# Building the input triangles a step ahead in a recurrent scan on one core: what a new order on three engines does to the time

## The chip, the cores and the metric

The kernel runs on 1 core of one Trainium2 chip. The metric is the device time of one execution in microseconds (us), less is better. Engines are named as the profile names them: PE is TensorE, DVE is VectorE, ACT is ScalarE, POOL is GpSimd, SP is SyncE, whose queue issues the transfers.

## The reference

The reference is a chain of four blocks on an input of 8 sequences of 128 positions with 128 channels: a recurrent layer, a latent attention, a gated linear recurrence, and 6 layers of windowed attention with a feed-forward block. Only the first is touched here:

```python
N, T, D, H = (64, 64, 128, 128)        # names of the block's own setup; here 8 sequences, 128 steps, 128 channels
xw = jnp.einsum('ntd,dh->nth', x, Wx) + b
def step(prev_h, xw_t):
    next_h = jnp.tanh(xw_t + prev_h @ Wh)
    return (next_h, next_h)
_, hs = jax.lax.scan(step, h0, jnp.swapaxes(xw, 0, 1))
```

A step needs the state of the step before it, so the 128 steps form one chain. The input term of a step does not depend on the state.

## The kernel before

The recurrent layer is computed in a way that keeps the rounding of a sequential sum. For each of the 8 sequences (two halves of 4) and each output channel, the running sums over the 128 input channels are formed first (the "guess"), and then what each addition rounds away (the "rest") is collected and added. So one step is a good deal of 128x512 work, for the state (names with h) and for the input (names with x):

- A **triangle** (L639, POOL) multiplies an upper triangular mask by the 4 sequences' values, 128x512. `tri[0]` (tile qT) is that of the state, `tri[1]` (tile kT) that of the input. For the state, DVE makes sequences 0 and 1 (L1094), ACT 2 and 3 (`triangle_mid`, L786), POOL 4 to 7. A matmul with the weights turns it into running sums: `sums_h` (L1495), `sums_x` (L1481).
- `offset_h` and `less_offset_h` (L1486, L1491, PE) are matmuls of one row that write a constant into the two guess banks of the state before `sums_h` adds to them, and take it off afterwards.
- `take_sums_x` (L793, L795, ACT) copies the input's sums out, `place_sums_x` (L646, L648, POOL) places them in `adds` (tile qkv_w), and `rests_x` (L1505, L1476, PE) computes the input's rests with diagonals that SP brings from memory (tile diag_x, L530). `place_rests_x` (L815, ACT) copies them into `adds`.
- `copy_guess_h` (L801), `less_guess_of_h` (L805) and `place_minus_h` (L810), all ACT, and `difference_h` (L1105, L1106, DVE) do the same for the state. `diagonal` (L653, POOL) and `lower_h` (L781, ACT) make its diagonals, and PE multiplies them (L1476, L1546).
- DVE folds everything: `fold_x(half)` (L1112) reduces a half of `adds`, `fold_h(half)` (L1116) reduces that and the state's banks, and then `tanh()` and `open_step` (L1093 to L1098) give the next state, `h_now`.

Each engine runs its own loop over the 128 steps, in its own written order, and waits on counting semaphores; DVE's loop has 4 steps in its body, the others 1 (SP 4). Every engine takes its instructions in that order. The order around the change, for one step: DVE does `fold_x(0)`, `difference_h(0)`, `fold_x(1)`, `fold_h(0)`, `fold_h(1)`, `tanh`, `open_step`. `fold_h(half)` waits for PE's state rests of the half and for `place_minus_h(half)`. PE does the state's sums, the state's rests, then for each half `sums_x` and `offset_h`, then `rests_x` of both halves. `sums_x(half)` waits for the input triangle and for `fold_h(half)` of the same step, whose bank it writes over. What PE does for the input in one step is for the next step.

Banks and tiles that tie the order: the input's triangle tile is single, so the next triangle can be written only when `sums_x` has read the last. The guess banks of the state (1 and 4) are free once the state's folds are done.

Of the kernel before, what the change touches and what calls it, by code (L numbers as in the profile page):

```python
# [24 lines left out]
T = 128  # L25
D = 128
# [34 lines left out]
REST_BANKS_H, GUESS_BANKS_H, MINUS_BANKS_H = (0, 3), (1, 4), (2, 5)  # L61
# [54 lines left out]
def program(nc, A, out):  # L116
    ctx = ExitStack()
    with ctx:
        def sb(name, shape, dt=F32):
            return ctx.enter_context(nc.sbuf_tensor(name, shape, dt))  # L120

        def sem(name):
            return ctx.enter_context(nc.semaphore(name))

        bank = ctx.enter_context(nc.psum_tensor("bank", [P, 8, BANK], F32))
# [43 lines left out]
        xT = sb("xT", [D, T + 2, NB])  # L169
# [74 lines left out]
        offset16 = sb("offset16", [1, 2 * D + BANK], BF16)  # L244
# [82 lines left out]
        tri_x = sem("tri_x")  # L327
# [5 lines left out]
        sum_ready = [sem("sum_h"), sem("sum_x")]  # L333
# [108 lines left out]
        def value(eng, x):  # L442
            return x if isinstance(x, int) else eng.snap(x)
# [138 lines left out]
        def _(pool):  # L582
# [54 lines left out]
            def triangle(n, src, half, done):  # L637
                rows = slice(4 * half, 4 * half + 4)
                pool.tensor_tensor(tri[n][:, rows, :], upto[:].unsqueeze(1).to_broadcast([P, 4, D]),  # L639
                                   src[:, rows].unsqueeze(2).to_broadcast([P, 4, D]), ALU.mult).then_inc(done, 1)  # L640

            def place_sums_x(half, count):
                rows = slice(4 * half, 4 * half + 4)
                src = guess_x[:, rows, 1:]
                pool.wait_ge(guessed, count)
                pool.tensor_tensor(adds[:, rows, :, 1], src,  # L646
                                   offset[:, 0:1].unsqueeze(2).to_broadcast([P, 4, D]), ALU.add)
                pool.tensor_scalar(adds[:, rows, 0:D - 1, 2], src[:, :, 0:D - 1], -1.0, OFFSET, ALU.mult, ALU.add).then_inc(  # L648
                    sum_placed_x, 1)
# [6 lines left out]
            def at_step(m):  # L656
                return xT[:, bass.ds(m, 1), :].rearrange("p a n -> p (a n)")
# [5 lines left out]
                triangle(1, xT[:, 0, :], half, tri_x)  # L663
            place_sums_x(0, 1)
            place_sums_x(1, 2)
            with pool.Fori(0, T) as t:
                this, two = value(pool, t + 1), value(pool, 2 * t)
                counts = [value(pool, two + n) for n in (1, 2, 3, 4)]
                pool.wait_ge(h_static, this)
                triangle(0, h_now[:], 1, tri_h_second)  # L670
                pool.wait_ge(split_h, this)
                diagonal(0, 0, 0, part[:, 0, 0:4], diag_upper_h)
                diagonal(0, 1, 0, part[:, 1, 0:4], diag_lower_h[0])
                diagonal(0, 0, 1, part[:, 0, 4:8], diag_upper_h)
                pool.tensor_copy(hT[:, :, bass.ds(value(pool, t + HT_AT), 1)].rearrange("p n a -> p (n a)"), h_now[:]).then_inc(h_ready, 1)
                later = at_step(this)
                for half in range(2):
                    pool.wait_ge(sum_ready[1], counts[half])
                    triangle(1, later, half, tri_x)
                pool.wait_ge(x_scanned, this)  # L680
                place_sums_x(0, counts[2])
                place_sums_x(1, counts[3])
# [88 lines left out]
        def _(act):  # L771
# [12 lines left out]
            def triangle_mid():  # L784
                for n in (2, 3):
                    ins = act.activation(tri[0][:, n, :], upto[:], ACT.Copy, scale=h_now[:, n:n + 1])  # L786
                ins.then_inc(tri_h_mid, 1)
# [25 lines left out]
            def place_rests_x(half, count):  # L813
                act.wait_ge(rest_ready[1], count)
                act.copy(adds[:, 4 * half:4 * half + 4, :, 0],  # L815
                         bank[:, REST_BANKS_X[half], :].rearrange("p (n i) -> p n i", i=D)).then_inc(rest_placed_x, 1)
# [5 lines left out]
            for half in range(2):  # L822
                take_sums_x(half, half + 1)
            place_rests_x(0, 1)
            with act.Fori(0, T) as t:
                this, two = value(act, t + 1), value(act, 2 * t)
                counts = [value(act, two + n) for n in (1, 2, 3, 4)]
                act.wait_ge(h_static, this)
                triangle_mid()
                place_rests_x(1, counts[1])  # L830
                copy_guess_h(0, counts[0])
                act.wait_ge(split_h, this)
                lower_h(4)
                copy_guess_h(1, counts[1])
                act.wait_ge(rest_placed_x, counts[1])
                less_guess_of_h()
                act.wait_ge(diff_ready, this)
                act.wait_ge(x_folded, this)
                place_minus_h(0)
                lower_h(6)  # L840
                act.wait_ge(x_scanned, this)
                place_minus_h(1)
                act.wait_ge(sum_placed_x, counts[1])
                act.wait_ge(rest_placed_x, counts[1])
                take_sums_x(0, counts[2])
                take_sums_x(1, counts[3])
                act.wait_ge(x_scanned, this)
                place_rests_x(0, counts[2])
            place_rests_x(1, 2 * T + 2)


            def latent(i, par, new, mid, old, ahead):
# [609 lines left out]
        def _(pe):  # L1462
# [18 lines left out]
                pe.matmul(bank[:, SUM_BANKS_X[half], :], wx[:], tri[1][:, 4 * half:4 * half + 4, :].rearrange("p n k -> p (n k)"),  # L1481
                          start=True, stop=True).then_inc(sum_ready[1], 1)

            def offset_h(half):

                pe.matmul(bank[:, GUESS_BANKS_H[half], :], offset16[:, 0:D], offset16[:, 2 * D:], start=True, stop=True,  # L1486
                          skip_group_check=True)

            def less_offset_h(half):

# [8 lines left out]
            def rests_x(half, count, landed):  # L1499
                a, b = 4 * half, 4 * half + 4  # L1500
                at = bank[:, REST_BANKS_X[half], :]
                rows = at.rearrange("p (n k) -> p n k", k=D)
                pe.wait_ge(guessed, count)
                pe.wait_ge(less_guess, count)
                pe.matmul(rows, eye[:], guess_x[:, a:b, 0:D], start=False, stop=True, skip_group_check=True)  # L1505
                pe.wait_ge(diag_x_ready[half], landed)
                for d in range(2):
                    for w in range(2):
                        ins = times(at, 1, w, d, a, b)
                ins.then_inc(rest_ready[1], 1)  # L1510
# [11 lines left out]
            sums_x(1, 2)  # L1522
            rests_x(0, 1, 16)
            rests_x(1, 2, 16)
            for half in range(2):
                offset_h(half)
            with pe.Fori(0, T) as t:
                this, two = value(pe, t + 1), value(pe, 2 * t)
                counts = [value(pe, two + n) for n in (1, 2, 3, 4)]
                landed = value(pe, 16 * t + 32)  # L1530
                pe.wait_ge(tri_h_first, this)
                sums_h(0, 0, 2)
                pe.wait_ge(tri_h_mid, this)
                sums_h(0, 2, 4)
                less_offset_h(0).then_inc(sum_ready[0], 1)
                pe.wait_ge(tri_h_second, this)
                sums_h(1, 4, 8)
                less_offset_h(1).then_inc(sum_ready[0], 1)

                for half in range(2):  # L1540
                    if half == 0:
                        pe.wait_ge(diff_ready, this)
                    else:
                        pe.wait_ge(guess_copied, counts[1])
                        pe.wait_ge(less_guess_h, this)
                        pe.matmul(bank_rows(REST_BANKS_H[1])[:, :, 1:], eye[:], guess_h[:, 4:8, 0:D - 1], start=False,  # L1546
                                  stop=True, skip_group_check=True)
                    for d, made, count in ((0, diag_upper_h, counts[half]), (1, diag_lower_h[half], (this, counts[1])[half])):
                        pe.wait_ge(made, count)
                        for w in range(2):  # L1550
                            ins = times(bank[:, REST_BANKS_H[half], :], 0, w, d, 4 * half, 4 * half + 4)
                    ins.then_inc(rest_ready[0], 1)
                for half in range(2):
                    pe.wait_ge(h_folded, counts[half])
                    sums_x(half, counts[2 + half])
                    offset_h(half)
                for half in range(2):
                    rests_x(half, counts[2 + half], landed)

            def transposed(dst, src, cols, n, done):  # L1560

# [125 lines left out]
            for half in range(2):  # L1687
                for b in range(4):
                    ins = pe.matmul(bank[:, half, b * D:(b + 1) * D], gate_c[:, 4 * half + b, :], wo2[:],
                                    start=True, stop=True)  # L1690
# [211 lines left out]
```

## Time and profile before

| | |
|---|---|
| time before, median of 3 runs | 2922.42 us (2922.38 to 2923.27) |
| the profiled execution's own time | 2922.38 us |
| its span in the profile | 2920.2 us |
| instructions | 51256 |
| the scan of 128 steps | from about 36 to about 1760 us of the span |
| TensorE clock granted, mean | 0.987 |

The span is the stretch from the first to the last instruction that the profiler recorded; the execution's own time is 2.2 us longer. A wait in the profile is idle time of an engine just before an instruction, put down to what released it. "Issue" is time in which an engine waited for nothing that the profile shows. In a timeline one row can stand for several equal instructions: its duration then runs from the start of the first to the end of the last.

### The profile page before, as it was taken

The page shows a single profiled execution, that of the slowest core. Times are in us where ns is not written, and L with a number is a line of the kernel's source. Part 1 is how long each engine was busy: PE and PEld are TensorE (multiplying, and loading weights), DVE is VectorE, ACT ScalarE, POOL GpSimd, SP SyncE. Part 2 cuts the span into 40 slices and gives each one's busy share as a digit, 9 for nine tenths or more (in the row PEclk, how much of TensorE's full clock was granted, in tenths as well). Part 3 has the DMA queues.
Part 4 walks back from the last instruction along what each step waited for, and adds up shares of the span by engine and source line. Part 5 has one row for each costly group of instructions (what it writes and reads, how often), then busy time and mean ns, then how long its engine had stood idle before and what let it go on. Part 6 is the DMA issues. An engine that isn't in the chain of part 4 may idle for free.

```text
span 2920.2 us, 51256 instructions
## 1 busy us (share of the span) xinstructions
PE 2677.8 (92%) x12721; PEld 1510.0 (52%) x12721; DVE 2643.7 (91%) x7086; ACT 1986.0 (68%) x4426; POOL 2213.5 (76%) x2416
## 2 busy tenths in 40 slices
PE   5999999999999999999999997868999999999997
PEld 2444444444444444444444445646666766667665
DVE  3999999999999999999999996648999999999996
ACT  2666666666666666666666663448888888888886
POOL 5777777777777777777777772029999999999994
PEclk9999999999999999999999999989999999999998
DMA  5343433334333333434333343000010101000000
GB/s 140 75 80 77 80 79 80 80 74 81 77 80 79 80 80 74 82 75 80 79 80 80 74 81 110 1 1 1 1 42 0 42 0 42 0 23 18 0 0 8
DMA packets 368013, 163.07 MB, mean 56 GB/s; under 512 B 285158, under 2 KB 298220, under 8 KB 367212
## 3 DMA queue, kind: packets, MB, share of 16 engines
q1 hardware_dynamic: 367980, 162.65, 25.9%
q8 instruction: 19, 0.31, 0.0%
q14 instruction: 14, 0.11, 0.0%
HBM read 156.81 MB, written 5.80 MB: 56 GB/s over the span
## 4 chain that ended last, share of the span: by engine, by line
DVE 49%; issue 19%; POOL 16%; PE 9%; ACT 3%; DMA 1%; POOLq 1%; SPq 1%; DVEq 0%; ACTq 0%
DVE bank L1116 15%; DVE bank L1112 9%; POOL qk L717 8%; PE bank L1495 4%; DVE sq L1085 3%; DVE bank L1085 3%; POOL rs L726 3%; DVE fix_trace L1182 3%; POOL qk L732 2%; DVE sq L1174 2%; ACT qkv_w L801 2%; DVE qT L1094 1%; POOL rs L725 1%; DVE q_seq L1085 1%; DVE bank L1195 1%
## 5 line engine op out<-in xcount | busy, mean ns | idle before, releaser
L646 POOL TENSOR_TENSOR qkv_w<-b,offset 128x512 f32<-128x512 f32 x258 | 269.1, 1043 | 356.6 <-ACT b L793 346.3
L1112 DVE TENSOR_REDUCE bank<-qkv_w 128x4 f32<-128x1536 f32 x256 | 449.4, 1755 | 51.3 <-ACT qkv_w L815 33.9
L1116 DVE TENSOR_REDUCE bank<-bank 128x4 f32<-128x1536 f32 x256 | 438.7, 1760 | 2.4
L793 ACT ACTIVATE b<-bank,offset 128x512 f32<-128x512 f32 x258 | 177.3, 687 | 348.7 <-PE bank L1481 348.7
L1476 PE MATMUL bank<-diag_x,w_part 128*128 128x512 f32 x1032 | 386.7, 496 | 12.4 <-DMA diag_x<-diag_ring 12.4
L653 POOL TENSOR_TENSOR diag_h<-eye,part 128x512 fp32r<-128x512 f32 x384 | 388.5, 1039 | 0.0
L726 POOL TENSOR_TENSOR rs<-rs,halfs 128x8 f32<-128x8 f32 x192 | 366.1, 1907 | 16.0
L1476 PE MATMUL bank<-diag_h,w_part 128*128 128x512 f32 x1024 | 342.7, 456 | 32.2 <-DVE bank L1106 32.2
L1481 PE MATMUL bank<-kT,wx 128*128 128x512 f32 x516 | 290.0, 644 | 74.0 <-DVE bank L1116 74.0
L815 ACT COPY qkv_w<-bank 128x512 f32<-128x512 f32 x258 | 219.5, 851 | 160.8 <-PE bank L1476 160.8
L1718 PE MATMUL bank<-qkv_w,xsT 128*128 (+1 forms) x576 | 309.5, 620 | 10.0 <-DVE rot_s L1331 7.7
L1495 PE MATMUL bank<-qT,wh 128*128 128x256 f32 (+1 forms) x768 | 289.0, 485 | 10.3
L1476 PEld LDWEIGHTS bank<-diag_x,w_part 128*128 128x128 f32 x1032 | 195.7, 190 | 160.7 <-issue 122.9
L1505 PE MATMUL bank<-b,eye 128*128 128x512 f32 x516 | 277.7, 620 | 0.2 <-ACT bank L795 0.2
L717 POOL TENSOR_TENSOR qk<-rot_c,rot_s 128x512 f32<-128x512 f32 x192 | 245.2, 1277 | 25.9 <-DVE rot_s L1331 25.9
L639 POOL TENSOR_TENSOR kT<-upto,xT 128x512 f32<-128x512 f32 x258 | 262.9, 1040 | 0.0
L1476 PEld LDWEIGHTS bank<-diag_h,w_part 128*128 128x128 f32 x1024 | 182.8, 188 | 152.1 <-issue 129.9
L648 POOL TENSOR_SCALAR qkv_w<-b 128x508 f32<-128x508 f32 x258 | 230.8, 894 | 17.5
L732 POOL TENSOR_TENSOR qk<-qk,rs 128x512 f32<-128x512 f32 x192 | 200.1, 1042 | 15.0
L801 ACT COPY qkv_w<-bank 128x512 f32<-128x512 f32 x256 | 150.0, 586 | 76.6 <-PE bank L1491 76.6
L639 POOL TENSOR_TENSOR qT<-upto,h_now 128x512 f32<-128x512 f32 x128 | 133.0, 1039 | 81.9 <-DVE h_now L1093 81.8
L781 ACT ACTIVATE diag_h<-eye,part 128x128 fp32r<-128x128 f32 x512 | 176.8, 397 | 0.0
(236 smaller groups left out, 6307.8 us busy)
## 6 DMA issues: line engine op xcount, KB each, us to landing
diag_x<-diag_ring SPq DMA_DIRECT2D x259, 512.0 KB, 6.3
qkv_w<-in_L_ffn_Wqkv SPq DMA_DIRECT2D x6, 1536.0 KB
diag_ring<-X SPq DMA_DIRECT2D x264, 4.0 KB, 5.3
diag_ring<-o_fin SPq DMA_DIRECT2D x8, 512.0 KB, 7.9
o_w<-in_L_ffn_Wo SPq DMA_DIRECT2D x6, 512.0 KB
w<-in_L_ffn_W SPq DMA_DIRECT2D x6, 341.0 KB
b<-in_L_ffn_b SPq DMA_DIRECT2D x6, 341.0 KB
w<-in_L_ffn_W SPq DMA_DIRECT2D x6, 128.0 KB
```

Source lines behind the costliest of these rows:

```text
L639: pool.tensor_tensor(tri[n][:, rows, :], upto[:].unsqueeze(1).to_broadcast([P, 4, D]), src[:, rows].unsqueeze(2).to_broadcast([P, 4, D]), ...
L646: pool.tensor_tensor(adds[:, rows, :, 1], src, offset[:, 0:1].unsqueeze(2).to_broadcast([P, 4, D]), ALU.add)
L653: pool.tensor_tensor(diag[n][:, d, rows, :], eye[:].unsqueeze(1).to_broadcast([P, 4, D]), values.unsqueeze(2).to_broadcast([P, 4, D]), ALU ...
L717: pool.tensor_tensor(o, c_, s_[:, :, ::-1, :], ALU.add).then_inc(rot_sum, 1)
L726: link(pool.tensor_tensor(rs[:, c, :], rs[:, c, :], halfs[:, 0:8], ALU.pow), rs_ready, eight + (2 * c + 2))
L1112: return dve.tensor_reduce(minus_h[half][:, :, D - 1], chain[:, rows, :], AX_X, ALU.add)
L1116: return dve.tensor_reduce(pre[:, 4 * half:4 * half + 4], links_h[half], mybir.AxisListType.XY, ALU.add)
L1476: return pe.matmul(dst, w_part[:, n, w], diag[n][:, d, a:b, :].rearrange("p n k -> p (n k)"), start=False, stop=True, skip_group_check=True)
L1481: pe.matmul(bank[:, SUM_BANKS_X[half], :], wx[:], tri[1][:, 4 * half:4 * half + 4, :].rearrange("p n k -> p (n k)"), start=True, stop=True ...
L1495: return pe.matmul(bank[:, GUESS_BANKS_H[half], (a - 4 * half) * D:(b - 4 * half) * D], wh[:], tri[0][:, a:b, :].rearrange("p n k -> p (n ...
L1505: pe.matmul(rows, eye[:], guess_x[:, a:b, 0:D], start=False, stop=True, skip_group_check=True)
L1718: pe.matmul(bank[:, c % 2, :], xsT[:, par, :], w[:, at:at + BANK], start=True, stop=True).then_inc(qkv_ready, 1)
```

## The change

Three engines get a new order within the scan's step; no engine computes anything else than before, but for two triangles that POOL makes ahead of the loop (and two that it makes past the end, which replace two that were already past it).

- POOL makes the input triangle one step further ahead. For it, it now waits inside the step for both `sums_x` of the same step, and only after that does it place the input's sums.
- ACT places the rests of half 1 at the end of the step, right behind those of half 0, instead of in the following step between `triangle_mid` and `copy_guess_h(0)`.
- PE writes the constant of both guess banks after `rests_x`, instead of one behind each `sums_x`.

```diff
             place_sums_x(0, 1)
             place_sums_x(1, 2)
+            for half in range(2):
+                triangle(1, xT[:, 1, :], half, tri_x)
             with pool.Fori(0, T) as t:
...
-                later = at_step(this)
+                later = at_step(value(pool, t + 2))
                 for half in range(2):
-                    pool.wait_ge(sum_ready[1], counts[half])
+                    pool.wait_ge(sum_ready[1], counts[2 + half])
                     triangle(1, later, half, tri_x)
                 pool.wait_ge(x_scanned, this)
                 place_sums_x(0, counts[2])
...
             place_rests_x(0, 1)
+            place_rests_x(1, 2)
             with act.Fori(0, T) as t:
...
                 triangle_mid()
-                place_rests_x(1, counts[1])
                 copy_guess_h(0, counts[0])
...
                 place_rests_x(0, counts[2])
-            place_rests_x(1, 2 * T + 2)
+                place_rests_x(1, counts[3])
...
-            def offset_h(half):
-
-                pe.matmul(bank[:, GUESS_BANKS_H[half], :], offset16[:, 0:D], offset16[:, 2 * D:], start=True, stop=True,
-                          skip_group_check=True)
+            def offset_h():
+
+                for which in GUESS_BANKS_H:
+                    pe.matmul(bank[:, which, :], offset16[:, 0:D], offset16[:, 2 * D:], start=True, stop=True,
+                              skip_group_check=True)
...
-            for half in range(2):
-                offset_h(half)
+            offset_h()
...
                     sums_x(half, counts[2 + half])
-                    offset_h(half)
                 for half in range(2):
                     rests_x(half, counts[2 + half], landed)
+                offset_h()
```

## Rows read from the trace of the kernel before

**Rows 1.** The page: busy time of each engine, and DMA issues with their landing.
```profile
PE 2677.8 (92%) x12721; PEld 1510.0 (52%) x12721; DVE 2643.7 (91%) x7086; ACT 1986.0 (68%) x4426; POOL 2213.5 (76%) x2416
...
diag_x<-diag_ring SPq DMA_DIRECT2D x259, 512.0 KB, 6.3
```
**Rows 2.** Busy time by stretches: length, PE, PEld, DVE, ACT, POOL, clock, DMA.
```profile
160.00:1680.00 1520.00, 1416.61 (x4071) 656.88 (x4069) 1473.35 (x4860) 970.90 (x1922) 1134.67 (x1244) 1.00 0.39 79
```
**Rows 3.** All waits of DVE from 79 to 1760 us.
```profile
DVE bank L1112 <- issue: 16.6, 31, 0.6
```
**Rows 4.** The chain of waits, over two steps and the next state: start, us, what.
```profile
804.06 0.17 DVE h_now L1093
...
807.03 0.16 DVE bank L1105
...
817.64 0.17 DVE h_now L1093
...
818.19 1.13 PE bank L1495 x4
...
819.68 0.59 ACT qkv_w L801
...
820.30 0.06 DVE bank L1105
...
822.74 1.59 DVE bank L1116
...
831.04 0.17 DVE h_now L1093
```
**Rows 5.** Timeline of ACT, 816 to 824 us.
```profile
816.43 0.86 ACT L815 COPY qkv_w<-bank 128x512 f32<-128x512 f32 x1 [1.13 <-PE bank L1476]
817.85 0.69 ACT L786 ACTIVATE qT<-upto,h_now 128x128 f32<-128x128 f32 x2 [0.56 <-DVE h_now L1093]
818.44 0.84 ACT L815 COPY qkv_w<-bank 128x512 f32<-128x512 f32 x1
...
822.05 0.56 ACT L810 ACTIVATE bank<-bank 128x508 f32<-128x508 f32 x1
```
**Rows 6.** Timeline of PE, 811 to 824 us (the row of 818.73 from a narrower window).
```profile
812.90 1.12 PE L1481 MATMUL bank<-kT,wx 128*128 128x512 f32 x2 [0.23 <-DVE bank L1116]
813.96 0.39 PE L1486 MATMUL bank<-offset 1*128 1x512 bf16 x1
814.27 1.12 PE L1505 MATMUL bank<-b,eye 128*128 128x512 f32 x2
...
816.63 1.50 PE L1476 MATMUL bank<-diag_x,w_part 128*128 128x512 f32 x4
...
818.73 0.59 PE L1495 MATMUL bank<-qT,wh 128*128 128x256 f32 x2
...
819.57 1.12 PE L1495 MATMUL bank<-qT,wh 128*128 128x512 f32 x2
...
822.80 1.48 PE L1476 MATMUL bank<-diag_h,w_part 128*128 128x512 f32 x4
```
**Rows 7.** Timeline of POOL, 813 to 824 us.
```profile
813.16 1.04 POOL L646 TENSOR_TENSOR qkv_w<-b,offset 128x512 f32<-128x512 f32 x1 [2.69 <-ACT b L793]
...
816.36 0.90 POOL L648 TENSOR_SCALAR qkv_w<-b 128x508 f32<-128x508 f32 x1
817.89 1.04 POOL L639 TENSOR_TENSOR qT<-upto,h_now 128x512 f32<-128x512 f32 x1 [0.64 <-DVE h_now L1093]
818.89 3.04 POOL L653 TENSOR_TENSOR diag_h<-eye,part 128x512 fp32r<-128x512 f32 x3
...
822.02 2.04 POOL L639 TENSOR_TENSOR kT<-upto,xT 128x512 f32<-128x512 f32 x2
```
**Rows 8.** Waits ahead of PE's input sums, 811 to 826 us.
```profile
PEld bank L1481 <- POOL kT L639: 1.6, 2, 0.8
```
**Rows 9.** Timeline of DVE, 818 us: its first fold of the step.
```profile
818.42 1.76 DVE L1112 TENSOR_REDUCE bank<-qkv_w 128x4 f32<-128x1536 f32 x1
```

## The prediction

> **What bounds the kernel now.** I read the page first: PE is busy 92% and DVE 91% of the span [rows 1], which names two candidates and decides nothing. The busy time by stretches, read for the scan alone, does: DVE is busy 1473 of 1520 us there, 97%, with PE at 93% and ACT and POOL at 64% and 75% [rows 2]. DVE's waits come next. In 1681 us of the scan it sat idle 16.6 us by the profile, 31 times, once in each turn of its loop [rows 3]. So DVE nearly always has work, and what can still matter is who hands it that work.
>
> The chain of waits shows that. I take two neighbouring steps and measure from h_now, the copy of the new state. The step from 804.06 contains DVE's loop turn and lasts 13.58 us, the one from 817.64 has none and lasts 13.40 us [rows 4]. One in four has the turn, so the mean is 13.445 us, and 128 of them are 1721 us of 2922. In the turn step DVE reaches L1105 at +2.97 from its own earlier work. In the other step the chain leaves DVE: h_now, PE's state sums (818.19), the copy L801 on ACT (819.68 to 820.27), and only then L1105 at 820.30, +2.66 [rows 4]. So in three steps of four a path over PE and ACT ends last ahead of L1105, and any delay on it is paid. In the fourth it has 0.31 us to spare. From the first L1116 on, DVE runs through: 8.30 us to the next h_now (822.74 to 831.04) [rows 4].
>
> The starts on the other engines after h_now (817.64) are the ones to look at. ACT's triangle_mid starts at +0.21, after an idle 0.56; POOL's state triangle at +0.25, after an idle 0.64 [rows 5, 7]. Those idle times are the slack of ACT's and POOL's ends of step.
>
> **Where the removed waits stood.** The input triangles are what the diff moves. The profile puts an idle weight load ahead of L1481 down to POOL's triangle, 1.6 us in two steps [rows 8]. The times say otherwise: the triangles of 822.02 are both done at 824.06 [rows 7], and the same matmul of the other half, at 812.90, starts on a DVE fold [rows 6]. The folds free the banks that these sums overwrite; a triangle ready a step earlier lets PE start nothing earlier. Worth: 0. Nor does the copy that ACT sheds from between triangle_mid and L801 bring anything: L801 came 0.40 us after ACT was free, on PE (818.44 + 0.84 = 819.28 against 819.68) [rows 4, 5].
>
> **PE's constants.** L1486 sat between 813.96 and 814.27, where the next matmul started [rows 6]. Moved away, it lets rests_x start and end 0.31 us earlier. The other L1486 sat in a wait for a fold and gives nothing. Behind rests_x the two cost 0.62 us, starting from where 816.63 + 1.50 = 818.13 was less the 0.31: 817.82, and the first state sums at about 818.4 instead of 818.19 [rows 6]. That is 0.2 us late, on the first pair only; below, the second pair waits for something later, so it counts 0. Were that cover gone it would cost 0.2.
>
> **ACT's copy at the end of the step.** place_rests_x(1) needs the end of rests_x(1): 817.82, and the last time such a copy started 0.1 us behind its matmul (816.43 against 816.33), so 817.92, +0.28 [rows 5, 6]. It is issued ahead of triangle_mid now, and ACT takes instructions in order. A copy lasts 0.84 and its follower starts about 0.1 before its end, as 818.44 does against 817.85 + 0.69 = 818.54 [rows 5]. So triangle_mid runs from +1.02 (818.66) to 819.35, where it ran from 817.85 to 818.54. The second pair of state sums, at 818.73 now, starts at 819.40: 0.67 later [rows 5, 6]. Its slack of 0.19 is in that number. Behind it on ACT wait copy_guess_h(0) and all the state's copies; behind it on PE L1491. L801 ends at 820.94, L1105 starts at 820.97 (+3.33), and the first L1116, 2.44 us behind it as now, at 823.41, +5.77 [rows 4]. The bounds of this term: below, the copy hides as it does now, 0; above, the full slot plus the wait for PE without the 0.31, 0.67 + 0.31 = 0.98. I take 0.67, since each piece has its row. The Trainium skill (ScalarE: Activation LUTs, section "What ACT_TABLE_LOAD costs") puts an ACTIVATE with immediate operands at 186 ns plus 0.833 ns an element, with 93 ns of overlap: an estimate of 0.52 us a slot for 512 elements, which would make this term 0.45. The row has 0.84 us for this copy, which writes with a stride, so the row is used.
>
> **POOL's triangles in the wait.** They now wait for both sums_x. The second ends at 812.90 + 1.12 = 814.02 [rows 6], -3.62 from the next h_now, and this distance stays, because both hang on the same DVE fold. Then one triangle (1.02, half of 2.04) and the four placements, 813.16 to 816.36 + 0.90 = 817.26, 4.10 us [rows 7]. With 0.07 for the start, that ends at -3.62 + 0.07 + 1.02 + 4.10 = +1.57. It ended at -0.38. The state triangle starts at +1.61 instead of +0.25 and ends at +2.65. PE's sums of half 1, now at 819.57 = +1.93, start at +2.71: 0.78 later [rows 6, 7]. From there the spacings of now lead over L801 and L805 to place_minus_h(0), which ends at 822.05 + 0.56 = 822.61 [rows 5], +4.97 now and +5.75 then, so the first L1116 could start at +5.79. Bounds: below, 0 if other work were later still; above, the whole shift of 1.36 us. POOL's diagonals come 1.36 later too: the first two end at about +4.66 against a need near +4.7 (PE's half 0 waits for L1106), the third at +5.7 against PE's half 1 near +5.8 (now 822.80, +5.16, plus 0.67) [rows 6, 7]. They just fit.
>
> **The sum.** The two delays are parallel, not added: +5.77 over ACT, +5.79 over POOL. The first L1116 is at +5.79, and with 8.30 behind it a step lasts 14.09 us, with DVE's loop turn or without, since that turn is covered by the new wait. That is 0.69 more than 13.40 and 0.51 more than 13.58, on average 0.645. The input's transfers do not matter: one lands in 6.3 us and has most of a step [rows 1]. The two triangles ahead of the loop (2 us, once) are left out. So 128 x 0.645 = 83 us on the profiled execution's 2922.38 (2.2 us more than its span), which is the median of the runs to 0.04 us: 3005 us, 2.8% more.
>
> **Rivals.** Every one changes the 0.645. *The diagonals decide (A).* If POOL's later diagonals reach PE after they are needed, the whole 1.36 comes through at the state rests less what the fold hides; their margin is only 0.1 us. Halfway, 1.0 us a step, gives 2922 + 128 = 3050 us. For it: the margins; against: PE needs each of them only after its predecessor. *ACT and POOL are absorbed in part (B).* If the copy takes a shorter slot, or POOL's placements follow closer than they do now, 0.35 a step remains, about half: 2967 us. *No change (C):* both delays fit into the idle 0.56 and 0.64 after all, 2922 us. It needs rests_x(1) to end 0.7 us earlier than the 0.31 brings, for which I see nothing. *Faster (D), the other side:* the path to L801 gets shorter, as ACT is rid of the copy ahead of it. It decides if L801 starts when ACT is free, not when PE is. Then the three steps in four lose their wait of about 0.12 us ahead of L1105 (the first fold ends at 818.42 + 1.76 = 820.18, L1105 starts at 820.30 [rows 4, 9]): 96 x 0.12 = 12 us, 2911 us. The PE row of 819.57 and the idle 0.40 speak against it.
>
> **Chances.** Forecast 0.62, A 0.14, B 0.14, C 0.04, D 0.06. The forecast's own range is 2985 to 3025. The range for 8 in 10 reaches into A and B: 2962 to 3045. This kernel's measurement can tell about 0.2% from no change. Slower by over 0.2%: 0.90, within 0.2% 0.04, faster 0.06.
>
> **What would show it.** In the profile after: steps of 14.1 us without a difference between those with DVE's loop turn and those without; ACT's L815 twice in a row, and L786 starting 1.0 us after h_now, not 0.2; POOL without idle time ahead of its state triangle, which starts 1.6 us after h_now; DVE with new waits, about 0.7 us a step, ahead of L1105 (for ACT's L801) or the first L1116 (for L810); DVE's busy time unchanged. L1481 still starts on DVE's fold. I am wrong if ACT's copy of half 1 ends before h_now, if DVE's instructions themselves get longer or shorter where POOL's work now lies beside others, or if PE stalls on the diagonals.

## The result and the profile after

The changed kernel took 3118.55 us in the median of 4 runs (3103.71 to 3172.81), against 2922.85 us (2922.38 to 2924.66) before: 1.064 times, 95% interval 1.058 to 1.070. The ratio is of the fast runs alone, so without that of 3172.81, which lies over 1.5% above the fastest; the median has it in. The prediction was 3005 us, with a range of 2962 to 3045. The direction was right, the size was not: the loss is 196 us (187 by the ratio), not 83.

Six executions of the changed kernel have their mean granted TensorE clock on record, and they spread along it: 3091.48 us at 0.961, 3099.99 at 0.958, 3104.95 and 3103.71 at 0.956, 3132.15 at 0.946, 3172.81 at 0.931. The granted clock has two levels, 1.2 and 2.4 GHz, so the time at the lower one is twice the missing share of the span. From 3091.48 to 3132.15 it grows from 241 to 338 us, and the time by 41 us: 0.42 us for each us at the lower clock. Drawn back to the 0.987 of before (76 us, all outside the steady scan), 3091.48 becomes about 3022 us, an estimate. So the clock is a suspect for about half of the loss before any experiment.

The first lines of the changed kernel's page, with the same columns as [rows 1], and its row of the clock granted in 40 equal slices, in tenths (9 is 90% or more). Before, this row has nines through the whole scan:

```profile
span 3089.3 us, 51130 instructions
PE 2769.1 (90%) x12721; PEld 1526.5 (49%) x12721; DVE 2652.7 (86%) x7086; ACT 1981.7 (64%) x4426; POOL 2224.6 (72%) x2418
PEclk9999988999999999999999999998999999999998
```

The busy time by stretches, the same stretch as [rows 2]: the third last number is the clock, 0.95 and not 1.00.

```profile
160.00:1680.00 1520.00, 1362.32 (x3697) 610.54 (x3696) 1346.17 (x4428) 877.32 (x1745) 1036.83 (x1131) 0.95 0.35 71
```

All waits of DVE from 79 to 1900 us, which is the same part of the scan as in [rows 3]. Each row names what DVE waited for, the sum, how often and the longest:

```profile
DVE bank L1118 <- PE bank L1478: 71.3, 46, 2.0
DVE bank L1107 <- ACT qkv_w L803: 51.4, 93, 0.6
DVE bank L1118 <- ACT bank L812: 42.4, 90, 0.5
DVE bank L1114 <- ACT qkv_w L817: 16.6, 31, 0.6
```

The lines moved by two: L1118, L1107 and L1114 were L1116, L1105 and L1112. The first three rows are new, together 165 us, and the profiled execution is 169 us longer than before. DVE's work is nearly what it was (2652.7 us against 2643.7); nearly all of the loss is DVE waiting. The fourth row is the idle time of DVE's loop turn, as before (16.6 us, 31 times), only put down to ACT now. Two rows are waits for ACT, the two paths of the prediction. The first is one that it does not have: in 46 steps DVE waited for PE's state rests.

The chain of waits shows both kinds of step. The first block is part of a step with h_now at 804.73, the second of the next one, with h_now at 819.02. Times with a plus sign are from h_now:

```profile
804.37 1.04 POOL qkv_w L646
805.41 0.07 issue
805.48 0.11 POOL qkv_w L648
805.59 0.82 issue
...
806.45 1.05 POOL qT L639
...
807.54 1.13 PE bank L1498 x2
808.67 0.33 PE bank L1494
...
809.51 0.59 ACT bank L807
810.10 0.49 ACT bank L812
...
810.71 1.60 DVE bank L1118
```

```profile
821.83 1.89 PE bank L1498 x2
823.73 0.54 PE bank L1494
824.26 1.71 PE bank L1478 x4
...
826.04 1.74 DVE bank L1118
```

The first is the forecast path: POOL's placements (the "issue" of 0.82 is the rest of L648, of 0.89 us), its state triangle, PE's sums of half 1, ACT's copies, the fold. The fold starts at +5.98 and the step lasts 14.29 us. In the second the same two matmuls take 1.89 us, not 1.13, the chain stays on PE, the fold starts at +7.02, and the next h_now is at 834.47: 15.45 us.

The busy time of PE in short stretches of both steps (the first two rows are the step without the fall), with its instructions and the granted clock behind it:

```profile
805.20:806.70 1.50, 1.26 (x5) 1.00 1.10 222
806.70:807.50 0.80, 0.46 (x2) 1.00 0.55 4
...
819.50:820.30 0.80, 0.70 (x2) 1.00 0.94 300
820.30:821.80 1.50, 1.02 (x3) 1.00 0.91 61
821.80:824.10 2.30, 2.27 (x3) 0.55 0.48 37
824.10:826.00 1.90, 1.90 (x6) 0.64 0.72 232
```

In the 2.3 us before the fall PE was busy 1.72. Then the clock is at 1.2 GHz, not 2.4, for most of 4.2 us. The step before has the same 1.72 us of work in the same place (805.20 to 807.50) and no fall, so this figure does not tell the two apart.

The steps taken one by one say what the clock costs. From 107 to 1894 us, 88 steps passed at the full clock, and each lasted 14.26 to 14.31 us. The 33 that met the lower clock lasted 15.41 to 17.10 us, 1.75 us more on average, 58 us together.

### The profile page after: what moved, and what is told of

Its sections match the earlier page's. It is cut to its first block, busy times and chain, and to the rows that moved or that the text cites. A ratio compares the mean times of both kernels' runs of the same rounds, so it can differ in the third digit from the quotient of the medians.

```text
span 3089.3 us, 51130 instructions
## 1 busy us (share of the span) xinstructions
PE 2769.1 (90%) x12721; PEld 1526.5 (49%) x12721; DVE 2652.7 (86%) x7086; ACT 1981.7 (64%) x4426; POOL 2224.6 (72%) x2418
## 4 chain that ended last, share of the span: by engine, by line
POOL 33%; issue 22%; PE 21%; DVE 15%; ACT 4%; POOLq 2%; DMA 1%; SPq 1%; DVEq 0%; ACTq 0%
DVE bank L1118 13%; POOL qkv_w L646 9%; POOL qk L719 7%; PE bank L1498 5%; PE bank L1483 5%; POOL qT L639 4%; POOL qkv_w L648 4%; PE bank L1478 3%; POOL rs L728 3%; POOL kT L639 2%; POOL qk L734 2%; ACT bank L807 2%; PE bank L1494 2%; ACT bank L812 1%; POOL rs L727 1%
## 5 line engine op out<-in xcount | busy, mean ns | idle before, releaser
L639 POOL TENSOR_TENSOR kT<-upto,xT 128x512 f32<-128x512 f32 x260 | 270.7, 1042 | 572.2 <-PE bank L1483 572.1
L1118 DVE TENSOR_REDUCE bank<-bank 128x4 f32<-128x1536 f32 x256 | 442.6, 1762 | 115.4 <-PE bank L1478 71.3
L1114 DVE TENSOR_REDUCE bank<-qkv_w 128x4 f32<-128x1536 f32 x256 | 449.4, 1756 | 48.8 <-ACT qkv_w L817 48.1
L1498 PE MATMUL bank<-qT,wh 128*128 128x256 f32 (+1 forms) x768 | 348.4, 537 | 78.5 <-POOL qT L639 48.2
L1478 PE MATMUL bank<-diag_h,w_part 128*128 128x512 f32 x1024 | 393.0, 504 | 0.2 <-DVE bank L1108 0.2
L1478 PEld LDWEIGHTS bank<-diag_h,w_part 128*128 128x128 f32 x1024 | 197.2, 211 | 152.2 <-issue 81.4
L1508 PE MATMUL bank<-b,eye 128*128 128x512 f32 x516 | 264.3, 594 | 0.6 <-ACT bank L797 0.6
L648 POOL TENSOR_SCALAR qkv_w<-b 128x508 f32<-128x508 f32 x258 | 229.1, 888 | 17.4
L1498 PEld LDWEIGHTS bank<-qT,wh 128*128 128x128 f32 x768 | 116.9, 192 | 231.2 <-POOL qT L639 85.8
L1483 PEld LDWEIGHTS bank<-kT,wx 128*128 128x128 f32 x516 | 78.3, 188 | 274.7 <-issue 273.7
```

Of the source, the lines that this page charges most:

```text
L1114: return dve.tensor_reduce(minus_h[half][:, :, D - 1], chain[:, rows, :], AX_X, ALU.add)
L1118: return dve.tensor_reduce(pre[:, 4 * half:4 * half + 4], links_h[half], mybir.AxisListType.XY, ALU.add)
L1478: return pe.matmul(dst, w_part[:, n, w], diag[n][:, d, a:b, :].rearrange("p n k -> p (n k)"), start=False, stop=True, skip_group_check=True)
L1498: return pe.matmul(bank[:, GUESS_BANKS_H[half], (a - 4 * half) * D:(b - 4 * half) * D], wh[:], tri[0][:, a:b, :].rearrange("p n k -> p (n ...
```

## The experiments

All kernels compute the full output. Times are medians; ratios are to the kernel before, measured together with each. The clock given is the mean over the span, 0.987 for the kernel before. In the kernels with POOL's part the lines stand two or more further down. A theory is stated in the expectation that names it first.

**Each part alone.** The kernel before with POOL's edits of the diff:

```diff
+            for half in range(2):
+                triangle(1, xT[:, 1, :], half, tri_x)
...
-                later = at_step(this)
+                later = at_step(value(pool, t + 2))
...
-                    pool.wait_ge(sum_ready[1], counts[half])
+                    pool.wait_ge(sum_ready[1], counts[2 + half])
```

> The kernel before with POOL's part alone: input triangles a step further ahead, behind the waits for both input sums. Theory 1 (POOL's late state triangle sets the step, 14.29 us against 13.45 at full clock, and the rest of the loss is PE at the lower of its two clocks in some steps): 3030 us from the step alone, and 3030 to 3120 us with the falls of the clock, which show as a mean granted clock of 0.94 to 0.98. Theory 2 (the clock falls because PE's constants left a gap ahead of the second input sum): about 3030 us, clock 0.987 as before. Theory 3 (ACT's order carries the loss): 2922 to 2960 us.

Measured: 3030.38 us (3027.15 to 3032.83), 1.037 [1.035, 1.039], clock 0.987. The step's length came out as theory 1 has it (14.29 us), but the clock did not fall: the second half of theory 1 needs more than POOL's part. Its timeline has the POOL path: h_now at 805.08, the state triangle at +1.72, PE's wait for it, and the fold at 811.06, +5.98 as in the changed kernel. Its row of the scan comes first:

```profile
160.00:1680.00 1520.00, 1362.41 (x3831) 608.06 (x3831) 1389.21 (x4578) 914.19 (x1809) 1073.36 (x1172) 1.00 0.36 74
...
805.08 0.17 DVE L1095 COPY h_now<-bank 128x8 f32<-128x8 f32 x1
...
806.80 1.04 POOL L639 TENSOR_TENSOR qT<-upto,h_now 128x512 f32<-128x512 f32 x1
...
807.89 1.12 PE L1497 MATMUL bank<-qT,wh 128*128 128x512 f32 x2 [0.81 <-POOL qT L639]
...
811.06 3.43 DVE L1118 TENSOR_REDUCE bank<-bank 128x4 f32<-128x1536 f32 x2 [0.90 <-ACT bank L812]
```

The kernel before with ACT's edit alone:

```diff
+            place_rests_x(1, 2)
...
                 triangle_mid()
-                place_rests_x(1, counts[1])
...
                 place_rests_x(0, counts[2])
-            place_rests_x(1, 2 * T + 2)
+                place_rests_x(1, counts[3])
```

> The kernel before with ACT's part alone: the rests of half 1 copied at the end of the step. Without PE's part the input rests end 0.5 us later than in the changed kernel, so triangle_mid should start near +1.3 us after h_now and the second pair of state sums 0.95 us later than before. Theory 1 and 3: a step of about 14.3 us, 3030 us, more if the clock falls. If ACT's copy hides after all: 2922 us.

Measured: 3037.62 us (3036.81 to 3039.13), 1.039 [1.038, 1.041], clock 0.987. Here h_now is at 809.73; ACT's copy runs until 811.10 and PE waits 0.68 us for triangle_mid, and DVE 1.06 us for the copy L801:

```profile
810.23 0.87 ACT L815 COPY qkv_w<-bank 128x512 f32<-128x512 f32 x1 [0.88 <-PE bank L1476]
810.92 0.68 ACT L786 ACTIVATE qT<-upto,h_now 128x128 f32<-128x128 f32 x2
...
811.65 0.70 PE L1495 MATMUL bank<-qT,wh 128*128 128x256 f32 x2 [0.68 <-ACT qT L786]
...
813.33 0.17 DVE L1105 TENSOR_SCALAR bank<-qkv_w 128x4 f32<-128x4 f32 x1 [1.06 <-ACT qkv_w L801]
```

The kernel before with PE's edit alone:

```diff
                     sums_x(half, counts[2 + half])
-                    offset_h(half)
                 for half in range(2):
                     rests_x(half, counts[2 + half], landed)
+                for half in range(2):
+                    offset_h(half)
```

> The kernel before with PE's part alone: both constants written behind the input rests. Theory 1: no change, 2916 to 2930 us, clock 0.987. Theory 2: the gap ahead of the second input sum (0.54 us in the changed kernel, 0.23 before) lets the clock fall, mean clock under 0.98 and at least 2950 us.

Measured: 2922.77 us (2920.29 to 2924.96), 1.000 [0.999, 1.001], clock 0.987. The constants' place alone costs and brings nothing. Theory 2 as it was stated is out.

**POOL's part undone.** The changed kernel with the edits of the first diff reversed:

```diff
-            for half in range(2):
-                triangle(1, xT[:, 1, :], half, tri_x)
...
-                later = at_step(value(pool, t + 2))
+                later = at_step(this)
...
-                    pool.wait_ge(sum_ready[1], counts[2 + half])
+                    pool.wait_ge(sum_ready[1], counts[half])
```

> The changed kernel with POOL's part undone (ACT's and PE's parts stay). Theory 1: the second pair of state sums is 0.33 us late as in the changed kernel, which the steps without DVE's loop turn pay: about 13.7 us a step, 2950 to 2960 us, clock near 0.987. Theory 3: 3090 to 3120 us. Theory 2: 2955 us plus the falls of the clock, mean clock under 0.98.

Measured: 2971.96 us (2969.75 to 2973.57), 1.016 [1.015, 1.018], clock 0.986. The clock does not fall. ACT's and PE's parts together cost 49 us, 12 more than the upper end expected, as the steps with DVE's loop turn pay too: 13.83 us with the turn and 13.84 without, against 13.59 and 13.40 before (medians). Theory 3 is out. PE's part, worth nothing alone, takes 66 us off ACT's (3038 to 2972), since the rests end earlier for ACT's copy: it starts with h_now (810.94), where with ACT's part alone it starts 0.50 us behind it (810.23 against 809.73).

**Pairs with POOL.** The changed kernel with ACT's diff reversed:

```diff
-            place_rests_x(1, 2)
...
                 triangle_mid()
+                place_rests_x(1, counts[1])
...
-                place_rests_x(1, counts[3])
+            place_rests_x(1, 2 * T + 2)
```

> The changed kernel with ACT's part undone (POOL's and PE's parts stay). Neither POOL alone, ACT alone, PE alone nor ACT with PE made the clock fall, so it takes POOL's part with another. Theory P (POOL's wait and the gap of 0.54 us that PE's moved constants leave ahead of the second input sum, together): the clock falls here too, 3070 to 3130 us, mean clock 0.93 to 0.975. Theory A (it takes ACT's part, which splits PE's wait in two): 3030 us, clock 0.987.

Measured: 3106.96 us (3103.06 to 3110.72), 1.062 [1.061, 1.064], clock 0.954. The clock falls as in the changed kernel. POOL's and PE's parts do it together, each alone does not; ACT's part is not needed. PE's waits for POOL's triangle are at most 0.9 us here and with POOL's part alone, where the clock held: the wait is not enough.

The changed kernel with PE's diff reversed (`offset_h` takes the half again, which is left out here):

```diff
...
                     sums_x(half, counts[2 + half])
+                    offset_h(half)
                 for half in range(2):
                     rests_x(half, counts[2 + half], landed)
-                offset_h()
```

> The changed kernel with PE's part undone (POOL's and ACT's parts stay). Theory P: no falls of the clock; POOL's delay (3030 us alone) and ACT's (3038 us alone) lie side by side and do not add: 3035 to 3050 us, clock 0.987. Theory A: 3080 us or more, clock under 0.975. If the delays added: about 3145 us.

Measured: 3035.72 us (3034.65 to 3043.88), 1.038 [1.036, 1.040], clock 0.985 in the profiled execution, and 1.00 through the scan. POOL's delay (107 us alone) and ACT's (115) lie side by side: together they cost 111 us, not 222.

**Filling PE's waits.** If the lower clock is what costs the rest, work in PE's waits might hold it. The changed kernel with one more constant ahead of the wait for POOL's triangle, the same one-row matmul as the kernel's own:

```diff
+                pe.matmul(bank[:, GUESS_BANKS_H[1], :], offset16[:, 0:D], offset16[:, 2 * D:], start=True, stop=True,
+                          skip_group_check=True)
                 pe.wait_ge(tri_h_second, this)
```

> The changed kernel with one more constant written into the second guess bank (0.3 us of PE work whose result is the same) while PE waits for POOL's state triangle, a wait of 0.38 us. Nothing on the chain gets shorter. If all of the loss beyond 3030 us is the lower clock, and the clock falls for PE's waits: 3028 to 3040 us, clock 0.987. If something else costs the 88 us: 3100 us or more.

Measured: 3123.17 us (3083.09 to 3176.69, 5 runs), 1.069 [1.067, 1.071], clock 0.964 in the profiled execution. The clock was not held. And the same behind the first input sum, where the kernel before had it:

```diff
                     sums_x(half, counts[2 + half])
+                    if half == 0:
+                        pe.matmul(bank[:, GUESS_BANKS_H[0], :], offset16[:, 0:D], offset16[:, 2 * D:], start=True, stop=True,
+                                  skip_group_check=True)
```

> The changed kernel with one more constant written into the first guess bank behind the first input sum, where the kernel before had one: PE's gap ahead of the second input sum goes from 0.54 to 0.23 us, its waits for POOL and ACT stay. If either wait, filled, is enough to hold the clock: 3028 to 3040 us, clock 0.987, as for the filling at POOL's wait. If only the wait for POOL matters: the clock still falls, over 3060 us.

Measured: 3122.70 us (3098.61 to 3154.54), 1.064 [1.059, 1.070], clock 0.951. It was not held here either, so filling a wait with a one-row matmul does not hold the clock. What is left of theory P is only that it takes POOL's and PE's parts together; the gap ahead of the second input sum, back at 0.23 us here, is not the cause.

**Other matmuls for the constants.** The next kernel leaves PE's order, the number of its instructions and the changed kernel's waits as they are, and writes the two constants with a 128-row matmul (identity times a bf16 tile that holds the constant):

```diff
...
+        twelve = sb("twelve", [P, BANK], BF16)
...
+            pool.memset(twelve[:], OFFSET)
...
                 for which in GUESS_BANKS_H:
-                    pe.matmul(bank[:, which, :], offset16[:, 0:D], offset16[:, 2 * D:], start=True, stop=True,
+                    pe.matmul(bank[:, which, :], eye16[:], twelve[:], start=True, stop=True,
                               skip_group_check=True)
```

> The changed kernel with its two constants at the end of the step written by a matmul of 128 rows (identity times a tile of the constant, the same result in the same bank) instead of one row; number, place and length of PE's instructions stay. Adding one-row matmuls into PE's waits had not raised the clock. Theory K (the clock falls for how PE is used around the state sums, and a one-row matmul counts for little in it): the clock rises, fully held it is 0.985 and 3028 to 3040 us. Theory L (it falls only for PE's waits, whatever fills the rest): as the changed kernel, 3090 to 3170 us, clock 0.93 to 0.96.

Measured: 3028.32 us (3026.60 to 3029.75), 1.036 [1.034, 1.037], clock 0.987. That is 90 us less than the changed kernel, with nothing on the chain shorter. Every step lasts about 14.28 us, as long as the full-clock steps of the changed kernel. The profiled execution of the changed kernel took 3091.48 us, 63 more than this, and its 33 steps at the lower clock lost 58 us. Its row of the scan, its PE timeline around the state sums, and DVE's waits in the scan from 160 to 1680 us:

```profile
160.00:1680.00 1520.00, 1351.84 (x3835) 599.50 (x3834) 1392.87 (x4581) 909.55 (x1810) 1073.39 (x1173) 1.00 0.36 74
```

```profile
805.55 0.61 PE L1491 MATMUL bank<-twelve,eye 128*128 128x512 bf16 x2
806.29 0.70 PE L1500 MATMUL bank<-qT,wh 128*128 128x256 f32 x2
807.20 0.70 PE L1500 MATMUL bank<-qT,wh 128*128 128x256 f32 x2 [0.21 <-ACT qT L790]
807.83 0.39 PE L1496 MATMUL bank<-offset 1*128 1x512 bf16 x1
808.55 1.13 PE L1500 MATMUL bank<-qT,wh 128*128 128x512 f32 x2 [0.34 <-POOL qT L641]
```

```profile
DVE bank L1120 <- ACT bank L814: 48.4, 106, 0.5
DVE bank L1109 <- ACT qkv_w L805: 44.5, 80, 0.6
DVE bank L1116 <- ACT qkv_w L819: 14.5, 27, 0.5
```

The clock is 1.00, the waits of PE are still there (0.21 and 0.34 us), and DVE's waits for PE's rests are gone. The two waits for ACT stay, 92.9 us in 106 steps, 0.88 us each. A matmul of 128 rows also loads weights of 128 rows and reads other data; which of these holds the clock is not told apart.

The changed kernel with a 128-row matmul in the wait for POOL, where the one-row one had not helped (the lines for the tile `twelve` are left out):

```diff
...
+                pe.matmul(bank[:, GUESS_BANKS_H[1], :], eye16[:], twelve[:], start=True, stop=True, skip_group_check=True)
                 pe.wait_ge(tri_h_second, this)
```

> The changed kernel with one constant matmul of 128 rows added while PE waits for POOL's state triangle (the one-row filling of the same place gave 3123 us). Theory K: clock up, 3028 to 3050 us if fully held. Theory L: the wait is filled as it was by the one-row matmul, so again about 3120 us.

Measured: 3029.54 us (3027.89 to 3031.84), 1.036 [1.035, 1.038], clock 0.988. The clock was held. In its place the one-row matmul gave 3123 us. The 128-row one closes PE's wait for POOL's triangle, of which the one-row one leaves up to 0.2 us; so this pair alone does not separate the rows from the closed wait. The kernel ahead of it, which keeps both waits and held the clock, shows that closing them is not needed.

The changed kernel with the (one-row) constants between the input's sums and rests:

```diff
                     sums_x(half, counts[2 + half])
+                offset_h()
                 for half in range(2):
                     rests_x(half, counts[2 + half], landed)
-                offset_h()
```

> The changed kernel with the two constants written behind both input sums and ahead of the input rests, so that the rests end later and full matmuls lie closer to the state sums; the amount of PE work is that of the changed kernel. If the place of the work is what lets the clock fall: clock 0.985, 3030 to 3050 us, with the rests ending about 0.6 us later and the state triangle of POOL still the last. If the total of PE's idle time in a step is what counts: the clock falls as in the changed kernel, over 3080 us.

Measured: 3065.74 us (3065.39 to 3068.89), 1.049 [1.047, 1.050], clock 0.985. The clock holds, with the same amount of one-row work in another place. PE's waits changed with it: it now waits up to 0.9 us for ACT's `triangle_mid` and not for POOL. PE is busy 1316 us of the 1520, less than in any other kernel here, and the clock is 1.00. The time is above the 3030 to 3050 expected, for another reason: the rests end later, and DVE now waits for ACT, as with ACT's part alone. The stretch of 1520 us, and the waits in it:

```profile
160.00:1680.00 1520.00, 1315.58 (x3760) 593.69 (x3758) 1365.87 (x4499) 889.88 (x1774) 1053.62 (x1150) 1.00 0.36 73
...
PE bank L1498 <- ACT qT L788: 92.8, 104, 0.9
...
DVE bank L1107 <- ACT qkv_w L803: 118.6, 104, 1.3
```

And both 128-row edits in one kernel:

```diff
...
-                    pe.matmul(bank[:, which, :], offset16[:, 0:D], offset16[:, 2 * D:], start=True, stop=True,
+                    pe.matmul(bank[:, which, :], eye16[:], twelve[:], start=True, stop=True,
...
+                pe.matmul(bank[:, GUESS_BANKS_H[1], :], eye16[:], twelve[:], start=True, stop=True, skip_group_check=True)
                 pe.wait_ge(tri_h_second, this)
```

> Both: constants of 128 rows at the end of the step, and one more of 128 rows in the wait for POOL. Theory K: the clock is held where one of the two alone may not do it, 3028 to 3040 us, clock 0.985 or more. Theory L: 3090 us or more.

Measured: 3029.73 us (3029.32 to 3032.33), 1.036 [1.034, 1.038], clock 0.987. One of the two was enough, and nothing more is to be had from the clock: about 3028 us is the time of the new order at full clock.

## Why the prediction was wrong

**What failed: the clock was taken as fixed.** The sum has one step time for all 128 steps, from durations of PE that held only at 2.4 GHz. The trace of before gave 1.00 through the scan, and I drew no line from "PE will wait more" to "PE may run slower". No rival had it; A has PE late, but for POOL's diagonals. With the constants in 128 rows the same order takes 3028 us; with them in one row 3118: 90 us of the 196 are the lower clock (about 83 of 187 by the ratios, 1.036 and 1.064). The other 105 us are the longer step, forecast as 83; with that miss alone the time, 3028 us, would have been inside the range. The falls hit some steps and not others, and more of them in one run than in another: six runs of one kernel spread over 81 us, along their granted clock. The Trainium skill (TensorE: Matmul & The Clock Gate, "A second HAM failure mode: psum-queue depth-cycling") describes a kernel whose clock swings because TensorE idles in small gaps between groups of matmuls. The trace agrees as far as small gaps go, 0.17 and 0.38 us ahead of the fall at 821.8; the kernel with 0.21 and 0.34 us of the same gaps held its clock, so the gaps alone are not it here.

**The change of the step, 0.645 us forecast.** It measures (3028.32 - 2923.74) / 128 = 0.82 us. The way is right, several pieces are off:

- *POOL, the state triangle at +1.61*: measured +1.72 (806.45 - 804.73), because the second triangle started 0.18 us behind its sum, not 0.07. PE's sums of half 1 came at +2.81, not +2.71, and the fold started 0.13 us behind ACT's copy, not 0.04, now out of a wait of 0.48 us: +5.98, not +5.79. From there 8.31 us follow, 8.30 forecast: 14.29 for 14.09.
- *ACT, the second pair 0.67 late*: too much. The timeline of the changed kernel:

```profile
804.60 0.60 PE L1489 MATMUL bank<-offset 1*128 1x512 bf16 x2
804.71 0.86 ACT L817 COPY qkv_w<-bank 128x512 f32<-128x512 f32 x1 [0.86 <-PE bank L1478]
...
805.27 0.70 PE L1498 MATMUL bank<-qT,wh 128*128 128x256 f32 x2
805.40 0.69 ACT L788 ACTIVATE qT<-upto,h_now 128x128 f32<-128x128 f32 x2
...
806.14 0.70 PE L1498 MATMUL bank<-qT,wh 128*128 128x256 f32 x2 [0.17 <-ACT qT L788]
```

  The copy starts at -0.02, not at +0.28, and triangle_mid at +0.67, not +1.02, so the second pair is at +1.41 against +1.09: 0.32 late. L1107 came at +3.08 (807.81), where +3.33 was forecast.
- *PE's constants, 0.31 us freed*: measured 0.53, which is most of why ACT's copy came earlier than forecast. From the second input sum to the end of the rests it was 818.13 - 812.90 = 5.23 us [rows 6] and is 4.70 (814.27 to 818.97).
- *The sum of the two*: parallel, as said. Alone they cost 107 and 115 us, together 111 (without PE's part).
- *The copy's slot*, 0.74 us forecast from its row: measured 0.69 (804.71 to 805.40). The figure of the Trainium skill (ScalarE: Activation LUTs, section "What ACT_TABLE_LOAD costs") would have made it 0.52 us, an estimate; the trace of this copy, which writes with a stride, does not agree.

**The steps that held.** The triangles made ahead start nothing earlier: PE's input sums still follow a DVE fold, and POOL's part alone is 107 us slower. ACT's L801 gains nothing. Steps with and without DVE's loop turn are equal at full clock (14.28 to 14.30 us in the median). DVE's own work is unchanged. At full clock the fold does not wait for POOL's diagonals: a weight load of PE waited up to 0.33 us for one (that of 809.54), but PE's products with the diagonals of half 0 were done at 810.28 and ACT's copy L812 at 810.58, so rival A did not come. Nor did B, C and D.

**Open.** What PE's work must be like for the clock to stay is not settled. Shown is: one-row constants behind the rests with POOL's late triangle let it fall; 128-row ones in the same place, a 128-row one in the wait, or the one-row ones moved ahead of the rests held it; one-row ones in either wait did not. Neither PE's busy share nor its longest wait sorts these kernels: POOL's part alone, with PE busy 1362 us of 1520 as in the changed kernel and waits of 0.9 us, kept the clock.

## What to carry to other kernels

An engine with idle time at the end of its step has it as slack in front of the next step's first job: work that waits for a late event may not be moved into it, however early its own result is wanted. Two delays on paths that meet at the same fold do not add (111 us for 107 and 115), so undoing one alone gives back little. Where a change makes TensorE wait more in a loop that runs at full clock, price the step at both clocks, and look at what kind of matmuls lie around the new waits (here one-row or 128-row); a wide run-to-run spread that follows the granted clock is its sign.

## What was not expected of the hardware

- The clock fell with PE busy 90% of the scan, at waits of at most 0.4 us ahead of the state sums; the kernel before, PE busy 93%, had no fall, and the one with 128-row constants, 89%, none either.
- A one-row matmul of 128x512 in bf16 cost the matmuls around it more than its 0.31 us: without it the next group (L1508) started 0.96 us behind the sums, not 1.37, its weight load already under way at 0.85.
